# Two layer normalisations per batch: from VectorE's subtract and multiply to ScalarE's scale and shift

## The diff under test

Both normalisations of a batch (XN for the block, XNR for the router) leave VectorE and become ScalarE activations `x * rstd + shift`. GpSimd makes the shift, minus the mean times the inverse deviation, with two further operations behind the power. On ScalarE XNR of b-1 stands behind the activations of b+1; XN of b+3 is made in body b, where VectorE made XN of b+2 before. GpSimd's inverse deviation of b+3 comes ahead of the low part of the experts' weights. VectorE's moments wait for the normalisation of the batch before.

```diff
 # ScalarE
+            def normalise(b, p):
+                q = p * B + b
+                act.wait_ge(rs_done, q + 1)
+                if p or after_first(b):
+                    act.wait_ge(t_done, q * KD)
+                for t in range(T):
+                    last = act.activation(XN[:, t, :], X[:, bass.ds(b * T + t, 1), :].squeeze(1), ACT.Identity,
+                                          scale=rstd[:, t:t + 1], bias=shift[:, t:t + 1])
+                last.then_inc(xn_done, 1)
+
+            def route_normalise(b, f, parity):
+                r = f * B + b
+                act.wait_ge(r_rs, r + 1)
+                if f or not isinstance(b, int) or b >= 2:
+                    act.wait_ge(r_scattered[parity], (r >> 1) * 2 * T * 16)
+                for t in range(T):
+                    last = act.activation(XNR[parity][:, t, 0:D], X[:, bass.ds(b * T + t, 1), :].squeeze(1), ACT.Identity,
+                                          scale=rrstd[:, t:t + 1], bias=rshift[:, t:t + 1])
+                last.then_inc(r_xn, 1)
...
             def a_body(b, parity, has1, has2, has3, routes, ranks, turn_):
                 if has1:
                     inner(b + 1, (lambda: route_columns(b - 2, 0, parity)) if ranks else None)
...
+                if routes:
+                    route_normalise(b - 1, 0, 1 - parity)
                 if has2:
                     high_part(b + 2, LN_A, a_win, (b + 2) * MI)
+                if has3:
+                    normalise(b + 3, LN_A)
                 if routes:
                     route_copies(b - 1, 0)
                 we_high(b, parity, turn_)
...
             def last_routing(f, after):
-                if after == 4:
+                if after == 0:
+                    route_normalise(B - 1, f, 1)
+                elif after == 4:
...
             def b_body(b, parity, has1, has2, has3, routes, ranks):
                 if ranks:
                     route_columns(b - 2, 1, parity)
                 if has1:
                     kv_parts(b + 1, range(T))
                     q_part(b + 1)
+                if routes:
+                    route_normalise(b - 1, 1, 1 - parity)
                 affine(b)
                 if has1:
                     u_part(b + 1)
                 if routes:
                     route_copies(b - 1, 1)
                 if has2:
                     high_part(b + 2, LN_B, b_u, (b + 2) * KD)
+                if has3:
+                    normalise(b + 3, LN_B)
...
 # GpSimd (inv_std; route_inv_std has the same two operations more)
-                pool.tensor_tensor(rstd[:, :], veps[:, :], minus_half[:, :], ALU.pow).then_inc(rs_done, 1)
+                pool.tensor_tensor(rstd[:, :], veps[:, :], minus_half[:, :], ALU.pow).then_inc(rs_pow, 1)
+                pool.wait_ge(rs_pow, 2 * q + 1)
+                pool.tensor_scalar(veps[:, :], mv[:, :, 0], -1.0, None, ALU.mult).then_inc(rs_pow, 1)
+                pool.wait_ge(rs_pow, 2 * q + 2)
+                pool.tensor_tensor(shift[:, :], veps[:, :], rstd[:, :], ALU.mult).then_inc(rs_done, 1)
...
                 if routed:
                     scatter(b - 2, 0, parity)
-                we_low(b, parity)
                 if has3:
                     inv_std(b + 3, LN_A)
+                we_low(b, parity)
...
 # VectorE
                 wait_apart(dve, st_done, q + 1)
+                if p or after_first(b):
+                    dve.wait_ge(xn_done, q)
                 for t in range(T):
                     last = dve.bn_aggr(mv[:, t, :], stats[:, t, :])
...
             def a_body(b, parity, has1, has2, has3, routes, ranks):
                 if routes:
                     route_moments(b - 1, 0)
-                if has2:
-                    normalise(b + 2, LN_A)
                 if ranks:
                     route_slots(b - 2, 0, parity)
                 if has1:
-                    channels(b + 1, Y[1 - parity], (lambda: route_normalise(b - 1, 0, 1 - parity)) if routes else None)
+                    channels(b + 1, Y[1 - parity])
...
             def b_body(b, parity, has1, has2, has3, routes, ranks):
                 if ranks:
                     route_slots(b - 2, 1, parity)
-                if has2:
-                    normalise(b + 2, LN_B)
...
                 out_moments(b)
...
-                if routes and has1:
-                    route_normalise(b - 1, 1, 1 - parity)
                 out_normalise(b)
```

More of the change, by code:

```diff
@@ L127, in build @@
         stats, mv = sb("stats", [P, T, 6]), sb("mv", [P, T, 2])
-        veps, rstd = sb("veps", [P, T]), sb("rstd", [P, T])
+        veps, rstd, shift = sb("veps", [P, T]), sb("rstd", [P, T]), sb("shift", [P, T])
         XN = sb("XN", [P, T, D])
@@ L167, in build @@
         rstats, rmv = sb("rstats", [P, T, 6]), sb("rmv", [P, T, 2])
-        rveps, rrstd = sb("rveps", [P, T]), sb("rrstd", [P, T])
+        rveps, rrstd, rshift = sb("rveps", [P, T]), sb("rrstd", [P, T]), sb("rshift", [P, T])
         XNR = [sb(f"XNR{i}", [P, T, ROW]) for i in range(2)]
@@ L212, in build @@
         arg_step, arg_done, trig_done, trig_t, trig_n = (sem(n) for n in ("arg_step", "arg_done", "trig_done", "trig_t", "trig_n"))
-        st_done, mv_done, rs_add, rs_done = sem("st_done"), sem("mv_done"), sem("rs_add"), sem("rs_done")
+        st_done, mv_done, rs_add, rs_pow, rs_done = (sem(n) for n in ("st_done", "mv_done", "rs_add", "rs_pow", "rs_done"))
         xn_done, t_done, hi_done, lo_done = sem("xn_done"), sem("t_done"), sem("hi_done"), sem("lo_done")
@@ L218, in build @@
             sem("a_" + n) for n in ("win", "silu", "xg", "scan", "y", "out", "x1"))
+        r_pow = sem("r_pow")
         r_st, r_mv, r_add, r_rs, r_xn, r_t, r_xt, r_logit, r_lg, r_m8, r_mi, r_ei, r_gap = (
@@ L749, in we_high, with a_body @@
                 act.activation(we_h[:, :, bass.ds(e * D, D)], we_raw[ring], ACT.Copy).then_inc(we_hi, 1)
-            def a_body(b, parity, has1, has2, routes, ranks, turn_):
+            def a_body(b, parity, has1, has2, has3, routes, ranks, turn_):
                 if has1:
@@ L764, in _ @@
             act.activation(unused[:, :], ones_f[0:2, 0:1], ACT.Silu)
+            normalise(0, LN_A)
             act.wait_ge(ld_win, 16)
@@ L768, in _ @@
             act.wait_ge(ld_par, 16)
+            normalise(1, LN_A)
             act.wait_ge(g_done, 1)
@@ L778, in _ @@
             act.activation(before[:, :], con[:, slice(*CON["before"])], ACT.Copy).then_inc(before_done, 1)
-            a_body(0, 0, True, True, False, False, 1)
-            a_body(1, 1, True, True, True, False, 1)
-            a_body(2, 0, True, True, True, True, 2)
+            normalise(2, LN_A)
+            a_body(0, 0, True, True, True, False, False, 1)
+            a_body(1, 1, True, True, True, True, False, 1)
+            a_body(2, 0, True, True, True, True, True, 2)
             with act.Fori(1, (B - 4) // 2) as i:
[L783 to L786, removed]
+                a_body(i * 2 + 1, 1, True, True, True, True, True, i + 1)
+                a_body(i * 2 + 2, 0, True, True, True, True, True, i + 2)
+            a_body(B - 3, 1, True, True, False, True, True, (B - 2) // 2)
+            a_body(B - 2, 0, True, False, False, True, True, B // 2)
             act.wait_ge(ld_be, 32)
@@ L790, in _ @@
                 act.activation(be_rows[0:2, h * NE * D // 2:(h + 1) * NE * D // 2], be_raw[h], ACT.Copy).then_inc(rows_hi, 1)
-            a_body(B - 1, 1, False, False, True, True, B // 2)
+            a_body(B - 1, 1, False, False, False, True, True, B // 2)
             route_columns(B - 2, 0, 0)
@@ L905, in affine, with b_body @@
                                    bias=lnb_s[:, c:c + 1]).then_inc(b_ona, 1)
-            def b_body(b, parity, has1, has2, routes, ranks):
+            def b_body(b, parity, has1, has2, has3, routes, ranks):
                 if ranks:
@@ L919, in b_body @@
                     high_part(b + 2, LN_B, b_u, (b + 2) * KD)
+                if has3:
+                    normalise(b + 3, LN_B)
+            normalise(0, LN_B)
             high_part(0, LN_B, None, 0)
+            normalise(1, LN_B)
             for s in range(AT_ONCE):
@@ L927, in _ @@
             high_part(1, LN_B, b_u, KD)
-            b_body(0, 0, True, True, False, False)
-            b_body(1, 1, True, True, True, False)
-            b_body(2, 0, True, True, True, True)
+            normalise(2, LN_B)
+            b_body(0, 0, True, True, True, False, False)
+            b_body(1, 1, True, True, True, True, False)
+            b_body(2, 0, True, True, True, True, True)
             with act.Fori(1, (B - 4) // 2) as i:
[L932 to L936, removed]
+                b_body(i * 2 + 1, 1, True, True, True, True, True)
+                b_body(i * 2 + 2, 0, True, True, True, True, True)
+            b_body(B - 3, 1, True, True, False, True, True)
+            b_body(B - 2, 0, True, False, False, True, True)
+            b_body(B - 1, 1, False, False, False, True, True)
             route_columns(B - 2, 1, 0)
```

(23 more changed lines are left out.)

## The computation

```python
def _layernorm(x, eps=1e-05):
    m = mean(x, -1); v = var(x, -1)
    return (x - m) / sqrt(v + eps)

def attn_a(x):                       # recurrent block
    xi = silu(x @ Win + bin_)
    h = h * 0.9 + xt[:, :, None] * Bp ; y = einsum('bij,ji->bi', h, Cp) + Dp * xt   # per step
    return y @ Wout + bout

def ffn(x):                          # 8 experts, the best 2 of each token
    gate = softmax(x @ Wg + bg); top 2, normalised to sum 1
    return sum over the 2 of gate_e * (x @ We[e].T + be[e])

def attn_b(x):                       # linear attention, 16 heads
    q, k, v, u = split(x @ Wqkvu.T + bqkvu); q, k = lrpe(silu(q)), lrpe(silu(k))
    out = layernorm(q @ (k.T @ v)) * ln_w + ln_b
    return (u * out) @ Wout.T + bout

x = x + attn_a(_layernorm(x)); x = x + ffn(_layernorm(x))
x = x + attn_b(_layernorm(x)); x = x + ffn(_layernorm(x))
```

## Where the time went without the edit

| | us |
|---|---|
| median of 3 runs | 746.74 (746.48 to 749.29) |
| the profiled execution, its own time | 754.47 |
| its span | 752.3 |
| TensorE busy | 598.0 (79%) |
| VectorE busy | 498.9 (66%) |
| GpSimd busy | 390.6 (52%) |
| ScalarE busy | 256.8 (34%) |

### One profiled run, no edit

One profiled execution on the slowest core, in us unless ns is written; L12 is line 12 of the kernel. 1 busy time (PEld: TensorE's weight loads), 2 busy tenths in 40 slices (PEclk: granted clock), 3 DMA queues, 4 the chain that ended last, 5 costly groups with the idle time before them and its releaser, 6 DMA issues.

```text
span 752.3 us, 14410 instructions
## 1 busy us (share of the span) xinstructions
PE 598.0 (79%) x3728; PEld 534.0 (71%) x3729; DVE 498.9 (66%) x1712; ACT 256.8 (34%) x538; POOL 390.6 (52%) x399
## 2 busy tenths in 40 slices
PE   2789888896877587779999898998976789767840
PEld 2578777775877576667888787787965679767840
DVE  4799888888647475755776757676556645535545
ACT  2634333441334254443332313223130244424530
POOL 2132777666677777850223552524325176777760
PEclk9899999998799879989999999999988787979985
DMA  9240121131655568620312413101201265657969
GB/s 322 88 128 15 71 72 58 64 114 65 188 173 180 173 160 281 200 75 1 57 29 58 85 58 57 58 15 43 93 22 58 67 187 154 211 152 244 288 225 335
DMA packets 64843, 92.56 MB, mean 123 GB/s; under 512 B 9464, under 2 KB 49283, under 8 KB 64780
## 3 DMA queue, kind: packets, MB, share of 16 engines
q1 hardware_dynamic: 41392, 41.63, 19.2%
q0 software_dynamic: 18592, 40.18, 16.9%
q10 hardware_dynamic: 4796, 9.99, 4.3%
HBM read 47.34 MB, written 48.59 MB: 128 GB/s over the span
## 4 chain that ended last, share of the span: by engine, by line
PE 41%; DVE 14%; issue 12%; POOL 10%; DMA 10%; SPq 4%; ACT 3%; POOLq 0%; DVEq 0%; ACTq 0%
POOL slots L972 6%; DMA chosen<-work,DEST 5%; PE ps L641 5%; PE ps L402 4%; PE ps L423 4%; PE ps L266 3%; PE ps L268 3%; PE ps L267 3%; DMA work<-slots 3%; PE ps L501 3%; PE ps L488 3%; POOL chosen L1021 3%; PE ps L502 2%; PE ps L503 2%; DVE work L1145 2%
## 5 line engine op out<-in xcount | busy, mean ns | idle before, releaser
L972 POOL DMA_INDIRECT slots<-XNR,IDX x128 | 141.0, 1102 | 118.5 <-DVE IDX L1234 83.2
L1021 POOL DMA_INDIRECT chosen<-work,DEST x160 | 170.5, 1065 | 55.0 <-issue 36.6
L809 ACT ACTIVATE work<-ps,GW 128x256 f32<-128x256 f32 x160 | 67.2, 472 | 118.5 <-PE ps L504 63.4
L488 PE MATMUL ps<-con,work 128*128 128x128 f32 x320 | 56.8, 309 | 36.0 <-DMA work<-slots 19.5
L488 PEld LDWEIGHTS ps<-con,work 128*128 128x128 f32 x320 | 41.3, 159 | 41.5 <-issue 24.7
L402 PE MATMUL ps<-wout_s,work 128*128 128x256 f32 x256 | 67.7, 416 | 0.0
L402 PEld LDWEIGHTS ps<-wout_s,work 128*128 128x128 f32 x256 | 51.9, 213 | 7.4
L501 PE MATMUL ps<-we_h,win_h 128*128 x160 | 50.8, 317 | 6.4 <-ACT work L809 3.9
L501 PE MATMUL ps<-we_h,XH 128*128 x160 | 52.3, 327 | 4.5 <-DVE XL L1413 4.5
L1401 DVE TENSOR_TENSOR IND<-BESIDE,EC 128x2 f32<-128x2 f32 x80 | 12.4, 156 | 64.4 <-DMA chosen<-work,DEST 64.4
L881 ACT ACTIVATE work<-ps 128x256 f32<-128x256 f32 x32 | 12.3, 384 | 111.4 <-PE ps L609 58.1
(11 more groups left out here) (188 smaller groups left out, 1668.2 us busy)
## 6 DMA issues: line engine op xcount, KB each, us to landing
work<-slots SPq DMA_DIRECT2D x160, 130.0 KB
work<-chosen ACTq DMA_DIRECT2D x8, 1024.0 KB
slots<-PAD SPq DMA_DIRECT2D x32, 130.0 KB
X<-chosen POOLq DMA_DIRECT2D x8, 512.0 KB, 5.9
out<-X SPq DMA_DIRECT2D x8, 512.0 KB, 5.4
work<-chosen SPq DMA_DIRECT2D x4, 1024.0 KB, 8.9
X<-x SPq DMA_DIRECT2D x1, 3072.0 KB, 19.1
chosen<-work,DEST POOLq DMA_INDIRECT x160
```

The costliest lines, as they stand in the source:

```text
L488: last = pe.transpose(ET4[j][:, at:at + P], XR[:, 2 * j + v, c * P:(c + 1) * P], ident)
L809: act.mul(YO[:, s, :], GB[j % 2][:, v * D:(v + 1) * D], GW[:, s:s + 1]).then_inc(e_y, 1)
L972: pool.indirect_dma_start(out=slots[half], out_offset=bass.IndirectOffsetOnAxis(ap=IDX[parity][:, j:j + 1], axis=0), in_=XNR[parity][:, t, ...
L1021: pool.indirect_dma_start(out=chosen[half], out_offset=bass.IndirectOffsetOnAxis(ap=DEST[:, s:s + 1], axis=0), in_=YO[:, s, :], in_offset= ...
```

## Expected

TensorE's order was taken to set the first stage, about 21 us a batch. The terms 18 + 3 - 5 + 4 summed to 20 us of loss, giving 766 us, range 755 to 777.

## Measured

Slower: a run takes 7.3% more time than it did.

The changed kernel takes 803.35 us (797.58 to 807.92, 4 runs) against 748.01 us (746.48 to 750.78): ratio 1.0729, 95% interval 1.0694 to 1.0765. The profiled execution took 807.92 us, with a span of 806.1 us. The forecast was 766 us, in a range of 755 to 777.

What follows compares the result with a forecast made beforehand.

Steps and rivals of the forecast that it cites:

- The held copies: First stage, bodies 2 to 4: ScalarE's XT copies wait behind XN for GpSimd's shift, delaying logits; 5.3 to 7 us each, about 18.
- body 1: First stage, the body with no scatter but the same new order on ScalarE: about 3 us lost.
- Bodies 5 to 7: First stage, last bodies: TensorE's 2.42 us wait for VectorE's normalisation of the routed rows goes, about -5 us.
- The attention stage: GpSimd's two small operations lie between scatters and the attention's normalisation: 0.6 us in some six bodies, about 4 us lost.
- The way to the other side: First stage: scatters and shift end before TensorE needs the copies; 2.42 us saved in six bodies, about 732 us; faster 0.07.

## Looking back

### Why the forecast had the direction and missed the size

**The main cause.** In the first stage ScalarE's normalisation of batch b+3 (XN) waits for a shift that is made late, and ScalarE's queue holds all that stands behind it. Where a body scatters, GpSimd makes the shift behind the eight scatters of batch b-2 (12.7 us); before the first scatter the shift waits for VectorE's moments, which come late in VectorE's program. With moments and shift both made ahead of the scatters, and every normalisation left on ScalarE in its place, the kernel took 751.03 us instead of 803.35, against 749 before: 52 of the 55 us go with the late shift. How they divide between moments and scatters was not tried. In the body from 122 to 145 us of the changed kernel the moments were ready at 133.4 us and the last scatter ended at 136.3, so GpSimd's part moved alone would bring the shift at most some 3 us forward, an estimate from these two times.

**The held copies, forecast 5.3 to 7 us a body, about 18 us in bodies 2 to 4.** The mechanism was right: scatters, shift, XN, the copies of the transposed routed rows, logits came in that order, and moving the copies ahead of XN gave back 31 us. The size was not. A body went from 21.1 to 30.8 us, 9.7 more, 29 in three bodies. The logits started 5.8 us later behind the ranks (19.2 us instead of 13.3), where the forecast had 5.3. In it XN was put at 1.4 us, from a row of a 256-column copy (0.38 us); with scale and shift read per partition an activation took 0.59 us and four took 2.07. The Trainium skill ("ScalarE: Activation LUTs", section "What ACT_TABLE_LOAD costs") states 186 ns plus 0.833 ns a column and about 93 ns for each operand of one value per partition; for 256 columns and two such operands that is an estimate of 585 ns, and the trace agrees: its median was 585. The logits behind the wait ran slowly about as forecast (3.36 us instead of 1.84; 3.58 measured). The term put at nothing was what came next: the next batch's products ran slowly too, 8.00 us instead of 5.70.

**The fill, and body 1, forecast about 3 us.** This is the step that failed, with the largest miss, about 13 us (bodies 2 to 4 missed by about 11): the forecast had no term for the fill and asked only what the wait did to the copies. ScalarE's queue holds the next batch's activations just as well, and the wait needs no scatter: for batch 3 GpSimd stood idle 12.77 us until VectorE's moments came. The changed kernel (first fence) and the kernel before (second):

```profile
40.44 2.07 ACT L714 ACTIVATE XN<-X,shift,rstd 128x256 f32<-128x256 f32 x4 [8.60 <-POOL shift L990]
42.42 1.24 ACT L752 ACTIVATE work<-ps,par 128x512 f32<-128x512 f32 x2
...
56.39 0.38 DVE L1170 BATCH_NORM_AGGREGATE mv<-stats 128x2 f32<-128x6 f32 x4
...
56.95 0.23 POOL L984 TENSOR_SCALAR veps<-mv 128x4 f32<-128x4 f32 x1 [12.77 <-DVE mv L1170]
...
58.96 2.07 ACT L714 ACTIVATE XN<-X,shift,rstd 128x256 f32<-128x256 f32 x4 [7.92 <-POOL shift L990]
...
61.46 1.24 ACT L752 ACTIVATE work<-ps,par 128x512 f32<-128x512 f32 x2
```

```profile
31.42 0.69 ACT L731 ACTIVATE work<-ps,par 128x512 f32<-128x512 f32 x1 [3.59 <-PE ps L268]
...
51.24 0.69 ACT L731 ACTIVATE work<-ps,par 128x512 f32<-128x512 f32 x1 [9.22 <-PE ps L268]
```

XN of batch 2, which stands ahead of the first body, waited until 40.44 us, and the activations of batch 1 behind it came at 42.42 us instead of 31.42. XN of batch 3 waited until 58.96 us, and those of batch 2 came at 61.46 us instead of 51.24; then XN of batch 4 held the first copies until 78.42 instead of 61.66. The first logits reached VectorE at 83.15 us instead of 67.47: 15.7 us lost there. With moments and shift made early in the bodies, 4.9 of these were left (72.40 us). The kernel with the copies ahead of XN shows that activations are held as well: ScalarE still waited 40.3 us for the shift, a body still took 24.1 us, and the kernel 772.1. The Trainium skill ("Perfetto Trace Analysis", section "Tensor Engine Instruction (MATMUL, LD_WEIGHTS)") calls the queues of ScalarE, VectorE and GpSimd strictly first in, first out; the traces here agree: no copy and no activation passed a waiting XN.

**Bodies 5 to 7, forecast about -5.** Measured -5.5: the lag behind the kernel before fell from 45.2 us at the logits of batch 3, which end body 4, to 39.7 at those of batch 6, which end body 7. That the number fits is partly luck. A wait of 2.42 us for VectorE's normalisation of the routed rows stood only in body 5 of the kernel before; body 6 had none, and in body 7 it was 4.00 us, of which 1.62 stayed.

**The attention stage, forecast about 4.** With both normalisations of the first stage put back on VectorE the kernel took 758.31 us, ratio 1.0134 (1.0071 to 1.0197): about 10 us for the rest of the change, somewhat more than twice the forecast. In the trace of the changed kernel the time from the first to the last inverse deviation of the attention's output grew by 6.3 us (219.0 to 225.3), and the stretch before it, from the ranks of batch 6, by 3.0. TensorE's waits for VectorE's normalised attention output grew from 13.9 to 17.2 us, near the forecast; its wait for the stage's first XN, 4.05 us where it had waited 2.05 for another input, was not in the forecast. The rest is not explained. The kernel with both put back has the same attention code and took 221.6 us from the first to the last inverse deviation, and its profiled span is only 4.1 us longer than that of the kernel before (756.4 and 752.3), whose profiled execution was itself above its median (754.47 us against 748). How the cost splits between ScalarE's normalisation ahead of the affine step, GpSimd's two operations and the first two batches' XN was not tried.

**The way to the other side, about 732 us if shift and scatters end before TensorE needs the copies.** The condition did not hold in the changed kernel (TensorE waited 10.00 us for them). When it was made to hold, the time was 751.03, not 732. The gain that the forecast saw in the earlier normalisation of the routed rows (XNR) is real, 10.5 us (758.31 with it on VectorE against 747.86 with it on ScalarE, XN of the first stage on VectorE in both), and the rest of the change takes about as much back.

The sum by runs: XN on ScalarE in the first stage costs 55.5 us (803.35 less 747.86), the routed rows' normalisation there (XNR) brings 10.5, and the rest of the change, attention and GpSimd's operations, costs about 9 to 10.

### What to carry to other kernels

Before an operation moves to an engine with time to spare, look up when its last input is made and what stands behind it in the new queue: an engine 34% busy can still hold the whole pipeline, because one early wait stops everything that follows it. Follow each held item, also those of the next round and of the fill, since moving one victim out of the way only lets the wait find the next one. Look for the cure on the producer's side too, and follow the input through every engine that makes it: ScalarE's same operations in the same order cost almost nothing here once VectorE's moments and GpSimd's shift both ran ahead of the scatters.

### What was not expected of the hardware

The granted clock's loss lasted beyond the work that came first after the wait: after 10.00 us of idle TensorE the logits ran at 0.50 for 3.7 us, and the following 8 us had a mean of 0.68, some 4 us for each body beyond the wait itself (1.7 and 2.3 us). The kernel before paid less of the same: behind its wait of 2.42 us the transposes and the first eight output products took 4.1 us (from 101.43 to 105.55), against 2.4 in the changed kernel, where that wait was gone. Where the long wait was gone as well, the stretch of a body, 90 to 110 us in the kernel with the early shift, was at 1.00:

```profile
90.00:110.00 20.00, 20.00 (x116) 17.41 (x115) 18.93 (x72) 13.93 (x28) 16.66 (x19) 1.00 0.21 74
```

A layer normalisation as four activations of 256 columns took 2.07 us on ScalarE against 1.38 on VectorE, so moving the 128 operations put 63 us on one engine for 42 taken off the other.
